# Spreading inverse norms of queries and keys by 32-row matmuls in two row groups of the TensorE array

## What was changed

Each of the two spreads contracts over the 32 rows of its strip in place of all 128. The queries' strip and the keys' strip of a unit are neighbouring row groups of the array. The wait for bank 2 stands ahead of both matmuls instead of between them. The values computed are the same.

```diff
-                        pe.matmul(bank[1][:, :], take[:, 2 * (kb % 2), :], rsp[:, :], start=True, stop=True)
                         key_bank_free(f0)
-                        pe.matmul(bank[2][:, :], take[:, 2 * (kb % 2) + 1, :], rsp[:, :], start=True, stop=True)\
-                            .then_inc(S["nb_mm"], 1)
+                        for i in range(2):
+                            s = 2 * (kb % 2) + i
+                            rows = slice(32 * s, 32 * s + 32)
+                            m = pe.matmul(bank[1 + i][:, :], take[rows, s, :], rsp[rows, :], start=True, stop=True)
+                        m.then_inc(S["nb_mm"], 1)
```

## The program it belongs to

```python
def l2norm(t):
    return t / jnp.maximum(jnp.linalg.norm(t, axis=-1, keepdims=True), 1e-12)

def attn_layer(x, Wqkv, qs, ksc, Wo):          # x: 2 x 1024 x 128, 16 heads of 64
    qkv = x @ Wqkv
    q, k, v = jnp.split(qkv, 3, -1)
    ...
    q = l2norm(q) * qs
    k = l2norm(k) * ksc
    ...
    q = q * cos * scale + rotate_half(q) * sin * scale
    k = k * cos * inv + rotate_half(k) * sin * inv
    out = local_attention(q, k, v)              # windows of 32, QK_SCALE = 8
    return out.transpose(0, 2, 1, 3).reshape(b, n, INNER) @ Wo
for i in range(DEPTH):                          # DEPTH = 6
    x = attn_layer(shift_tokens(x), ...) + x
    x = ffn_layer(shift_tokens(x), ...) + x
```

## Baseline

| | |
|---|---|
| time, median of 3 runs | 4278.9 us (4273.93 to 4289.5) |
| profiled execution, its own time | 4266.5 us |
| its span | 4264.8 us |
| TensorE matmul (PE) busy | 3939.0 us, 92% |
| TensorE weight load (PEld) busy | 2386.4 us, 56% |
| VectorE (DVE) busy | 3159.2 us, 74% |
| ScalarE (ACT) busy | 3038.3 us, 71% |
| GpSimd (POOL) busy | 1809.0 us, 42% |
| 600 to 1600 us, within the first stack: PE busy | 972.16 us of 1000, granted clock 0.99 |
| the same: DVE, ACT busy | 791.25 us, 776.57 us |
| L940, L942: the two spreads | 384 matmuls each |
| DVE idle until L942 | 498.0 us, 339 times |

### Profiler output for the unedited kernel

The page is one execution under the profiler, slowest core; times in us unless marked ns, Lnnn a source line. Parts: engine busy times, 40 slices in busy tenths (PEclk is TensorE's granted clock), DMA queues, the critical chain, the costliest instruction groups (busy, mean ns, idle before and its releaser), DMA issues. The chain is left out here.

```text
span 4264.8 us, 112685 instructions
## 1 busy us (share of the span) xinstructions
PE 3939.0 (92%) x43857; PEld 2386.4 (56%) x43857; DVE 3159.2 (74%) x4169; ACT 3038.3 (71%) x7076; POOL 1809.0 (42%) x1071
## 2 busy tenths in 40 slices
PE   7997999999999999999967589999999999999997
PEld 3443666656555655556536446565566565665664
DVE  5774878878877877778735478778778787887785
ACT  3555777777778777777762267787777777777876
POOL 3112444444444444444404534444444444444442
PEclk8998999999999999999986699999999999999999
DMA  2212444444444444444300044444444444444442
GB/s 44 32 22 74 104 112 104 109 106 99 110 104 95 113 103 103 108 103 103 75 11 3 3 122 108 111 96 114 104 95 111 100 109 98 107 107 103 96 103 50
DMA packets 232525, 380.84 MB, mean 89 GB/s; under 512 B 59364, under 2 KB 122336, under 8 KB 231688
## 3 DMA queue, kind: packets, MB, share of 16 engines
q1 hardware_dynamic: 231560, 372.20, 37.5%
q10 hardware_dynamic: 384, 0.79, 0.1%
HBM read 39.22 MB, written 1.05 MB: 9 GB/s over the span
## 5 line engine op out<-in xcount | busy, mean ns | idle before, releaser
L839 POOL TENSOR_TENSOR b_roll<-b_roll,b_sws 128x1024 f32<-128x1024 f32 x384 | 910.1, 2370 | 1741.0 <-DMA b_sws<-b_roll 1741.0
L1205 DVE SCALAR_TENSOR_TENSOR b_roll<-ps,b_qks,b_rot 128x1024 f32<-128x1024 f32 x768 | 956.3, 1278 | 109.5 <-ACT b_sq L1135 72.3
L1120 ACT ACTIVATE b_prob<-ps,b_nmx 128x96 f32<-128x96 f32 x3072 | 756.0, 374 | 0.7 <-DVE b_nmx L1226 0.2
L1253 DVE TENSOR_TENSOR b_roll<-b_roll,ps 128x512 f32<-128x512 f32 x384 | 264.1, 688 | 503.1 <-PE ps L942 498.0
L844 POOL TENSOR_TENSOR b_prob<-b_prob,b_rinv 128x768 f32<-128x768 f32 x384 | 566.1, 1474 | 119.7 <-DVE b_rinv L1267 118.6
L881 PEld LDWEIGHTS ps<-ident,b_prob 128*128 128x128 f32 x3072 | 381.4, 142 | 309.6 <-issue 254.2
L881 PE MATMUL ps<-ident,b_prob 128*128 128x128 f32 x3072 | 468.3, 275 | 49.9 <-issue 28.4
L1072 ACT ACTIVATE b_pT<-ps 128x512 f32<-128x512 f32 x768 | 488.5, 636 | 29.1 <-PE ps L881 28.5
L1012 PE MATMUL ps<-b_wqkv,b_xs 128*128 128x256 f32 x1536 | 408.3, 388 | 35.0 <-DVE b_roll L1205 34.9
L934 PE MATMUL ps<-b_oT,b_wo 128*128 128x512 f32 x768 | 405.7, 610 | 14.7 <-ACT b_oT L1087 12.0
L903 PEld LDWEIGHTS ps<-b_pT,b_vs 128*64 128x64 f32 x6144 | 310.1, 137 | 184.2 <-issue 159.9
(11 more groups left out here) (290 smaller groups left out, 6956.9 us busy)
## 6 DMA issues: line engine op xcount, KB each, us to landing
b_sws<-b_roll SPq DMA_DIRECT2D x1536, 128.0 KB, 2.3
b_vs<-b_va SPq DMA_DIRECT2D x384, 256.0 KB, 3.8
b_wqkv<-in_L_ffn_Wqkv SPq DMA_DIRECT2D x96, 192.0 KB, 3.6
b_xs<-y SPq DMA_DIRECT2D x126, 128.0 KB, 2.3
b_wo<-in_L_ffn_Wo SPq DMA_DIRECT2D x96, 64.0 KB, 3.2
b_xs<-y SPq DMA_DIRECT2D x42, 127.8 KB, 2.4
b_rot<-in_rot SPq DMA_DIRECT2D x2, 2048.0 KB, 8.0
b_w<-in_L_ffn_W SPq DMA_DIRECT2D x24, 170.5 KB
```

Of the source, the lines that this page charges most:

```text
L839: pool.tensor_tensor(prc[:, r, :, :], prc[:, r, :, :], sws[:, r % 2, :, :], ALU.add)\
L1120: g = act.activation(prob[:, kc, i, P - KEYS:P], wide[0][:, h * CH + m * KEYS:h * CH + (m + 1) * KEYS], ACT.Exp, bias=nmx[:, kc % 2, i:i + 1])
L1205: dve.scalar_tensor_tensor(out=two_runs((2 * r + i) * CH, (8 + 2 * (r % 2) + i) * CH), in0=both, scalar=scale, in1=rot[:, 2 * i:2 * i + 2, ...
```

## Forecast, written ahead of the run

TensorE, busy 972 of 1000 us, was taken to bound the kernel. Shape changes 0.38 + later start 0.03 - pass 0.23 = +0.18 us in 384 slots, 69 us, +66 after idle time: 4345 us, range 4265 to 4410.

## Timing with the edit

New time over old: 1.0078, so slower.

The kernel with the change takes 4312.85 us (median) against 4278.9 us before. The ratio is 1.0078, 95% interval 1.005 to 1.0106: 0.8% slower, 33 us (21 to 45). The profiled execution took 4312.85 us, its span is 4311.1 us. One of the five launches took 15401.12 us and doesn't enter the ratio, which compares fast runs with fast runs.

A forecast was written before the change was run, and what follows sets the result against it.

The forecast's parts named there:

- forecast of 66 us: Whole kernel: 0.18 us a slot times 384 is 69 us, less a few in idle time; slower given 0.71.
- 0.18 us: Each slot: 0.38 for two shape changes plus 0.03 for the later start minus 0.23 for the pass won.
- TensorE bounds the kernel there: Stretch where the change acts: TensorE busy 972 of 1000 us, so time added to its queue is kernel time.
- About 0.23 us is won by overlap: The two spreads: both row groups working at once removes about 0.23 us in each of 384 slots, 88 us.
- a later start of the second group: The two spreads: the second row group starts later, adding some 0.03 us a slot.
- Each change of shape costs about 0.19 us: Between spreads and full matmuls: about 0.09 us drain plus 0.10 us exposed weight load per change, two cost 0.38.
- transitions that the kernel already had: Trace before: full key projection to 64x64 tiles shows 0.09 us drain; back to full L1005 shows 0.10 us exposed load.
- Only a few of the us vanish in TensorE's idle time: All 384 slots: of 69 us added, a few vanish in TensorE's small idle time, leaving +66 us.

## Review

### Why the forecast of a slower kernel was right, and its size double

The main cause of the 0.8% (33 us) is that the two spreads, the matmuls that spread the norms of queries and keys, now have another array shape than the full matmuls on both sides of them, and TensorE pays for each change of shape. The work is done in 384 slots, one for each pair of heads and chunk of tokens in a layer. With the keys' spread alone on its 32 rows, so that no pass is saved, the slots that TensorE fills grew by 0.39 us, from 9.72 to 10.11, and the kernel took 4391.3 us against the 4276.83 of the kernel before on the same chip. Overlapping the two 32-row spreads gives one whole pass back, 0.23 us: with both on one row group, where they can't overlap (and the keys get the queries' norms), the same slots took 10.11 us and the kernel 4393.94, with the change 9.88. So 0.39 - 0.23 = 0.16 us a slot remain, which is what the slots show (9.72 to 9.88, 8.73 to 8.89).

Two things made the forecast of 66 us twice the 33 measured: it held every slot to be TensorE's, and five in 16 aren't bound by its queue alone, and it took 0.18 us for the 0.16. Point by point:

- *TensorE bounds the kernel there, as it is busy 972 of 1000 us, and its time is the kernel's time.* True of 11 slots in 16, which grew by 0.15 to 0.17 us, and the step that failed for the rest (below). A busy share of 97% did not show it, as a wait of 0.35 us in a slot was enough to take up the 0.16.
- *About 0.23 us is won by overlap, less 0.03 for a later start of the second group.* The 0.23 was right. The later start costs nothing: one 32-row spread needs 0.43 us until the projection, two in different groups 0.42. The Trainium skill, "TensorEngine Tiling (Array Packing)", section Key Properties, says that tiles work independently; the 0.23 us lost when both used one tile agrees.
- *Each change of shape costs about 0.19 us, 0.38 together.* Measured 0.39. It is made, to within 0.01 us of rounding, of 0.09 us between the end of the last full matmul and the first 32-row one (1508.88 to 1508.97); 0.20 us that one 32-row spread takes beyond the 0.23 us of a full one (0.43 until the next start, with the keys' spread alone on 32 rows), presumably its own exposed load and the way out, which no run separates; and 0.11 us by which the projection then takes longer (0.97 instead of 0.86), as its load no longer hides behind the matmul ahead. The forecast took these from transitions that the kernel already had, between full matmuls and 64x64 or 128x64 tiles, and the sum carried over to 32x128. That a 32-row matmul is merely slower whatever stands beside it is excluded: of two on one row group the second added 0.23 us, no more than a full one. The Trainium skill, "TensorEngine Tiling (Array Packing)", section Key Properties, also says that a change of tiling mode drains TensorE; the gap of 0.09 us agrees.
- *Only a few of the us vanish in TensorE's idle time, so +66 us.* This is the step that failed; the kernel lost 33 us (21 to 45). The sum was 0.18 us times 384 slots. A slot that TensorE fills lost 0.16, and only 11 in 16 lost it (one more lost 0.05): 0.106 us on average, 41 us in the two traces.

Why the four shortest slots in 16 lost nothing can be read from the two traces. In two of them, of 7.40 and 7.53 us before, and in the two of 7.84, the values' projection (L1012 before, L1014 after) waits for VectorE. The waits of TensorE before, and then after:

```profile
PE ps L1012 <- DVE b_roll L1205: 34.9, 106, 0.5
```

```profile
PE ps L1014 <- DVE b_roll L1207: 8.6, 30, 0.6
```

26 us of that wait are gone, and one for ScalarE ahead of the output projection (L934) is 5 us longer (12.0 us before, 17.4 after). So an estimate from these waits fits the slots: 0.16 us in 384 slots is 61 us, less 26, plus 5, is 40 us. The loop in the slots of 7.40 and 7.53 us runs from the end of the spreads over VectorE (its first product with the spread norms, L1253 before, L1255 after) to the values' projection, then over L934 to the next spreads. One slot of before, and the same one after, in the timelines:

```profile
675.59 0.69 DVE L1253 TENSOR_TENSOR b_roll<-b_roll,ps 128x512 f32<-128x512 f32 x1 [1.45 <-PE ps L942]
...
680.02 1.10 PE L1012 MATMUL ps<-b_wqkv,b_xs 128*128 128x256 f32 x4 [0.35 <-DVE b_roll L1205]
...
681.40 1.02 PE L934 MATMUL ps<-b_oT,b_wo 128*128 128x512 f32 x2
...
682.99 0.69 DVE L1253 TENSOR_TENSOR b_roll<-b_roll,ps 128x512 f32<-128x512 f32 x1 [1.06 <-PE ps L942]
```

```profile
685.79 0.69 DVE L1255 TENSOR_TENSOR b_roll<-b_roll,ps 128x512 f32<-128x512 f32 x1 [1.42 <-PE ps L944]
...
690.22 1.10 PE L1014 MATMUL ps<-b_wqkv,b_xs 128*128 128x256 f32 x4 [0.17 <-DVE b_roll L1207]
...
691.60 1.02 PE L934 MATMUL ps<-b_oT,b_wo 128*128 128x512 f32 x2
...
693.16 0.69 DVE L1255 TENSOR_TENSOR b_roll<-b_roll,ps 128x512 f32<-128x512 f32 x1 [1.03 <-PE ps L944]
```

VectorE's first product to the values' projection is 4.43 us in both, from there to L934 it is 1.38 in both, and from L934 to the next first product 1.59 before and 1.56 after. In that last stretch the pass saved makes up for the way in and for what a 32-row spread takes longer. So the pair of spreads ends no later than it did; only the projection behind it starts later and takes longer, and this falls into a wait that was there anyway (0.35 us, now 0.17). The slot went from 7.40 to 7.37 us. The other runs bear this out: with the keys' spread alone on 32 rows the last of the three stretches is 1.79 us (693.13 to 694.92) and the slot is 7.59; with a short 32-row matmul ahead of the full spreads it is 2.02 (648.71 to 650.73, read in a longer slot) and the slot is 7.82. These slots follow the end of the spreads, the eleven that grew the end of TensorE's queue; why the slot of 11.64 us grew by only 0.05 stays open.

The two slots of 7.84 us in each 16 stayed within 0.04 us in every run; ScalarE sets them. One of them before, and the same one after:

```profile
641.68 0.68 ACT L1126 ACTIVATE b_sq<-ps 128x512 f32<-128x512 f32 x1
...
646.03 0.59 ACT L1087 ACTIVATE b_oT<-ps 128x512 f32<-128x512 f32 x1
...
646.76 1.10 PE L934 MATMUL ps<-b_oT,b_wo 128*128 128x512 f32 x2 [0.35 <-ACT b_oT L1087]
```

```profile
651.62 0.68 ACT L1128 ACTIVATE b_sq<-ps 128x512 f32<-128x512 f32 x1
...
655.97 0.59 ACT L1089 ACTIVATE b_oT<-ps 128x512 f32<-128x512 f32 x1
...
656.70 1.10 PE L934 MATMUL ps<-b_oT,b_wo 128*128 128x512 f32 x2 [0.36 <-ACT b_oT L1089]
```

The output projection waits for ScalarE's copy of its input (L1087, L1089), and ScalarE has no idle time from its exponentials of this slot to those of the next (639.89 to 648.90 and 649.84 to 658.85, 9.01 us in both), so it reaches that copy no later for the slower spreads: 4.35 us behind its first squares in both.

The wait for the keys' bank, moved ahead of both spreads, had no run of its own, but two kernels without overlap differ in it: with the wait moved (both spreads on one row group) and with the wait between the spreads (the keys' alone on 32 rows) the slots took 10.11 us alike. Nor has any idle time of TensorE at the spreads it as its releaser. So it cost nothing that can be seen.

### What to carry to other kernels

Before a matmul is put on fewer rows of the array (one row group, 32 of its 128 rows), look at the shapes of its neighbours in TensorE's queue: here a detour out of the full shape and back cost 0.39 us, more than the one pass of 0.23 us that two overlapping groups save. By these figures such a change would pay where the neighbours have that shape already, or where the passes saved add up to more than the detour; neither was run. When the cost is summed over slots, sum it by kind of slot: what is added behind the result that the slowest engine waits for costs nothing in the slots which that engine sets, and what is added ahead of that result costs there too.

### What the runs showed of the hardware that was not expected

- A second 32-row matmul in another row group was free, not merely cheap: 0.42 us until the next matmul for two against 0.43 us for one, 512 columns each, both with all 128 output columns.
- A matmul of 64 columns on the full array, with no change of shape, cost 0.10 to 0.11 us where its stream at the pace of its neighbours (0.23 us for 512 columns) would be 0.03. The rest goes to the weight load of the matmul behind it (0.19 us long), which doesn't fit under it.
- A load for 32 rows is hardly shorter than one for 128 (181 against 190 ns, 128 columns each), so using a quarter of the rows saves nothing there.
